# The MLP and the Sobel stage as one program, with the edge channels in three chunks of 128

### What is the reference?

```python
def _layernorm(x, g, b, eps=1e-05):
    m = x.mean(-1, keepdims=True)
    v = ((x - m) ** 2).mean(-1, keepdims=True)
    return (x - m) * jax.lax.rsqrt(v + eps) * g + b
# L0, after the attention gives a (windows of 64 tokens, 192 channels):
m = _layernorm(a, ln2_g, ln2_b)
m = jax.nn.gelu(m @ fc1_w + fc1_b, approximate=False) @ fc2_w + fc2_b + a     # 192 -> 768 -> 192
# L1 on the same image x (2, 192, 112, 112):
sobel_x = [[-1, 0, 1], [-2, 0, 2], [-1, 0, 1]]
sobel_y = [[-1, -2, -1], [0, 0, 0], [1, 2, 1]]
edges = concatenate([depthwise3x3(x, sobel_x), depthwise3x3(x, sobel_y)], axis=1)   # 384 channels
fused = einsum('bchw,oc->bohw', edges, fusion_w) + fusion_b[None, :, None, None]
mu, var = mean and variance of fused over its 192 channels
normed = (fused - mu) * rsqrt(var + EPS) * ln_w[None, :, None, None] + ln_b[None, :, None, None]
x = x + jax.nn.gelu(normed, approximate=False)
# L2 (a ConvNeXt block with a 7x7 depthwise convolution) and L3 (13x13) follow, unchanged here
```

### Which lines change?

`mlp` and `sobel` become one block, so no program end and no meeting of the engines lies between them. The tiles of both sit at fixed offsets in one arena of 62,304 bytes a partition, where Sobel's early tiles overlie MLP tiles that are finished by then. The 384 edge channels are cut into three chunks of 128 instead of four of 96: all of U's first 128 channels, the other 64 of U beside 64 of V, and the last 128 of V. VectorE still makes four edge operations a strip. The bias comes in by a matmul with a left side of ones in float32r, for two blocks at a time, four to a strip; its two rows hold the high part and the rest of the bias. The Sobel weights are loaded at the start of the MLP and centred in its middle. The bias, the U and V rows of strips 0 and 1 and their edges come between the last pieces of the MLP. All of Sobel's loops, and the loop of the MLP's stores, are unrolled in Python. The rest of Sobel's per-strip work is the same as before.

```diff
+class Placed(Scope):
+
+    def __init__(self, nc, tag, base, plan):
+        self.nc, self.tag, self.base, self.plan = nc, tag, base, plan
+
+    def sb(self, name, shape, dtype=F32):
+        return self.nc.alloc_sbuf_tensor_at(f"{self.tag}_{name}", shape, dtype, offset=self.base + self.plan[name])
+
+
+ARENA = 62304
+MLP_PLAN = {"wa_hi": 0, "wa_lo": 3072, "wb_hi": 6144, "wb_lo": 9216, "ha_hi": 12288, "ha_lo": 14336, "hb": 16384, "xn": 18432, "hid": 19968,
+            "w2": 32256, "strips": 36864, "u": 51456, "carry": 55488, "x1": 56384, "b2": 57920, "ident": 58688, "b1": 59200,
+            "gb": 59232, "st": 59264, "live": 59456, "mv": 59584, "ve": 59648, "rs": 59680, "small": 59712}
+SOBEL_PLAN = {"xu": 0, "xm": 4032, "xv": 8512, "bias_r": 12992, "ones_r": 14528, "edge": 15040, "f": 36544, "sq": 58688, "row": 56384,
+              "bias": 57920, "wf": 59744, "mean": 62048, "ss": 62080, "ve": 62144, "rs": 62176, "mhalf": 62240}
...
+    KT, PARTS, REST = 3, 33, C - 128
+    SLAG, OPS, LAG = 5, 4, 4
+    U_ROWS, V_ROWS = 9, 10
+
+    def __init__(self, nc, a, d, X, PS, base):
+        self.nc, self.a, self.d, self.X, self.PS = nc, a, d, X, PS
+        s = Placed(nc, "sobel", base, SOBEL_PLAN)
+        self.wf = s.sb("wf", [128, self.KT, C])
+        self.bias = s.sb("bias", [self.PARTS, C])
+        self.bias_r = s.sb("bias_r", [self.PARTS, 2, C], F32R)
...
+        self.xu = s.sb("xu", [128, 9, HW])
+        self.xm = s.sb("xm", [128, 10, HW])
+        self.xv = s.sb("xv", [128, 10, HW])
+        self.edge = s.sb("edge", [128, 2, self.KT, BX, 128])
+        self.f = s.sb("f", [128, 2, BX, C])
...
+    def load_weights(self, sp):
+        sp.dma_start(self.wf[:, :, :], self.a["L1_conv_fusion_wT"].rearrange("(k p) n -> p k n", p=128)).then_inc(self.q["wloaded"], 16)
+
+    def clear_bias(self, pool):
+        self.nc.gpsimd.memset(self.bias[:, :], 0.0).then_inc(self.q["bzero"], 1)
+
+    def load_bias(self, sp):
+        sp.wait_ge(self.q["bzero"], 1)
+        for at_ in (0, self.PARTS - 1):
+            sp.dma_start(self.bias[at_:at_ + 1, :], self.a["L1_conv_fusion_b"].partition_broadcast(1)).then_inc(self.q["bloaded"], 16)
+
+    def load_rows(self, sp):
+        for i, name in enumerate(("ln_w", "ln_b")):
+            sp.dma_start(self.row[:, i, :], self.a["L1_conv_" + name].partition_broadcast(128)).then_inc(self.q["rloaded"], 16)
+
+    def load(self, sp, t):
+        d, q = self.d, self.q
+        img, first = t.n // BY, t.n % BY * 8
+        u, v = d["u"][img, :, first:first + 9, :], d["v"][img, :, first:first + 10, :]
+        parts = ((self.xu, slice(0, 128), 9, u[0:128]), (self.xm, slice(0, self.REST), 9, u[128:C]),
+                 (self.xm, slice(self.REST, 128), 10, v[0:self.REST]), (self.xv, slice(0, 128), 10, v[self.REST:C]))
+        for i, (tile, rows, lines, src) in enumerate(parts):
+            if t.reached(1):
+                sp.wait_ge(q["edges"], t.n * self.OPS - self.OPS + i + 1)
+            sp.dma_start(tile[rows, 0:lines, :], src).then_inc(self.loaded[i], 16)
...
+    def sync(self, sp, u_stored, v_stored):
+
+        sp.wait_ge(u_stored, 16 * NS * KC)
+        sp.wait_ge(v_stored, 16 * NS * KC + 16)
+        for j in range(2, NS):
+            self.load(sp, Step(0, j, NS))
+            if j >= self.SLAG:
+                self.store(sp, Step(0, j - self.SLAG, NS))
+        for j in range(NS - self.SLAG, NS):
+            self.store(sp, Step(0, j, NS))
+        sp.wait_ge(self.q["stored"], 16 * NS)
...
+    def split_bias(self, dve):
+
+        nc, q = self.nc, self.q
+        low = slice(self.PARTS - 1, self.PARTS)
+        nc.vector.tensor_scalar(self.ones_r[:, :], self.wf[0:self.PARTS, 0, 0:128], 0.0, 1.0, ALU.mult, ALU.add).then_inc(q["bsplit"], 1)
+        for e in range(2):
+            nc.vector.tensor_copy(self.bias_r[:, e, :], self.bias[:, :]).then_inc(q["bsplit"], 1)
+        dve.wait_ge(q["bsplit"], 3)
+        for e in range(2):
+            nc.vector.tensor_tensor(self.bias_r[low, e, :], self.bias[low, :], as_f32(self.bias_r[low, e, :]), ALU.subtract).then_inc(q["bsplit"], 1)
+
+    def edges(self, dve, t, half):
+        nc, q = self.nc, self.q
+        upper, lower = slice(0, self.REST), slice(self.REST, 128)
+        if half == 0:
+            if t.reached(2):
+                dve.wait_ge(q["fused"], t.n * BX - BX)
+            for i, (k, rows, tile) in enumerate(((0, slice(0, 128), self.xu), (1, upper, self.xm))):
+                dve.wait_ge(self.loaded[i], t.n * 16 + 16)
+                nc.vector.tensor_tensor(self.in_blocks(t, k, rows), self.rows8(tile[rows, 0:8, :]), self.rows8(tile[rows, 1:9, :]), ALU.add).then_inc(q["edges"], 1)
+        else:
+            for i, (k, rows, tile) in enumerate(((1, lower, self.xm), (2, slice(0, 128), self.xv))):
+                dve.wait_ge(self.loaded[2 + i], t.n * 16 + 16)
+                nc.vector.tensor_tensor(self.in_blocks(t, k, rows), self.rows8(tile[rows, 2:10, :]), self.rows8(tile[rows, 0:8, :]), ALU.subtract).then_inc(q["edges"], 1)
...
+    def vector(self, dve):
+        nc, q, X = self.nc, self.q, self.X
+        for j in range(2, NS + self.LAG):
+            t = Step(0, j, NS)
+            if t.inside(NS) and t.n > 1:
+                self.edges(dve, t, 0)
...
+                if b.n < 2:
+                    act.wait_ge(v_stored, 16 * (NS - 1 + b.n) * KC + 16)
...
+    def tensor(self, pe):
+        nc, q = self.nc, self.q
+        pe.wait_ge(q["centred"], self.KT)
+        pe.wait_ge(q["bsplit"], 5)
+        for i in range(NS):
+            t = Step(0, i, NS)
+            pe.wait_ge(q["edges"], t.n * self.OPS + self.OPS)
+            if t.reached(2):
+                pe.wait_ge(q["normed"], t.n * BX - BX)
+            for i in range((BX + 1) // 2):
+                n = min(2, BX - 2 * i)
+                nc.tensor.matmul(self.bank(t, i)[:, 0:n, 0:C], self.ones_r[:, :], self.bias_r[:, 0:n, :], start=True, stop=False)
+            for j in range(BX):
+                for k in range(self.KT):
+                    last = nc.tensor.matmul(self.psF(t, j), self.edge[:, t.buf(2), k, j, :], self.wf[:, k, :], start=False,
+                                            stop=(k == self.KT - 1 and (j % 2 == 1 or j == BX - 1)))
+                last.then_inc(q["fused"], 1)
...
-            for img in range(IMG):
-                with sp.Fori(0, BY // 2) as g:
-                    for j in range(2):
-                        for k in range(KC):
-                            done = (g * 2 + (j + img * BY)) * KC + k
-                            sp.wait_ge(q["summed"], done + 1)
-                            sp.dma_start(d["u"][img, k * CH:(k + 1) * CH, bass.ds(g * 16 + 8 * j, 9), :], u[:, :, :]).then_inc(q["u_stored"], 16)
-                            sp.wait_ge(q["smoothed"], done + 1)
-                            sp.wait_ge(q["v_stored"], done * 16 + 16)
-                            sp.dma_start(d["v"][img, k * CH:(k + 1) * CH, bass.ds(g * 16 + (8 * j + 1), 8), :], strip[:, j, k, :, 1:HW + 1]).then_inc(q["v_stored"], 16)
-            sp.wait_ge(q["u_stored"], 16 * NS * KC)
-            sp.wait_ge(q["v_stored"], 16 * NS * KC + 16)
+            edges.load_weights(sp)
+
+            for n_strip in range(NS):
+                img, first = n_strip // BY, n_strip % BY * 8
+                for k in range(KC):
+                    done = n_strip * KC + k
+                    sp.wait_ge(q["summed"], done + 1)
+                    sp.dma_start(d["u"][img, k * CH:(k + 1) * CH, first:first + 9, :], u[:, :, :]).then_inc(q["u_stored"], 16)
+                    if done == (NS - 1) * KC - 1:
+                        edges.load_bias(sp)
+                        sp.wait_ge(n.q["up"], NP * n.BANKS)
+                        edges.load(sp, Step(0, 0, NS))
+                    if done == (NS - 1) * KC:
+                        edges.load(sp, Step(0, 1, NS))
+                    sp.wait_ge(q["smoothed"], done + 1)
+                    sp.wait_ge(q["v_stored"], done * 16 + 16)
+                    sp.dma_start(d["v"][img, k * CH:(k + 1) * CH, first + 1:first + 9, :], strip[:, n_strip % 2, k, :, 1:HW + 1]).then_inc(q["v_stored"], 16)
+                    if done == (NS - 1) * KC:
+                        sp.wait_ge(q["x1t"], NP)
+                        sp.wait_ge(q["kept"], NB)
+                        edges.load_rows(sp)
+            edges.sync(sp, q["u_stored"], q["v_stored"])
...
+                if t.n == NP + 1:
+                    pool.wait_ge(q["biased"], NB)
+                    edges.clear_bias(pool)
             unrolled(NP, LAG, body)
+            edges.gpsimd(pool)
...
-            unrolled(NP, LAG, body, 2)
+            for j in range(2, NP + LAG):
+                body(Step(0, j, U))
+                if j == NP // 2:
+                    edges.centre_weights(dve)
+                if j == NP + 3:
+                    edges.centre_bias(dve)
+                    dve.wait_ge(n.q["up"], NP * n.BANKS)
+                    edges.split_bias(dve)
```

(158 more changed lines are left out.)

161 lines of the change are left out of this document (removed).

### What did one profiled run look like?

How to read it: one execution, slowest core, us unless ns; L and a number is a source line. 1 busy time by engine, 2 the same in 40 slices (tenths; PEclk the granted TensorE clock), 3 DMA queues, 4 the chain that set the end, 5 groups by cost and what they waited for, 6 DMA issues and landing times. The chain is left out here.

```text
span 3565.3 us, 86705 instructions
## 1 busy us (share of the span) xinstructions
PE 3428.0 (96%) x31958; PEld 3318.9 (93%) x31958; DVE 2390.6 (67%) x5936; ACT 1793.8 (50%) x5312; POOL 1064.5 (30%) x1951
## 2 busy tenths in 40 slices
PE   7999999999799999999969979999999899999999
PEld 6888898888699999999969979989999899999999
DVE  5777777777557666767669979979999311125554
ACT  4666666666444444444436656669999100002222
POOL 4333333333244444444325410014444223320000
PEclk9999999999899999999989989999999899999999
DMA  1455666610011121211168865647777788877775
GB/s 36 140 192 193 205 238 233 234 46 24 21 34 50 51 55 46 55 51 51 51 164 258 252 194 188 197 129 197 197 197 197 222 252 254 253 233 228 224 229 174
DMA packets 472785, 556.43 MB, mean 156 GB/s; under 512 B 78259, under 2 KB 331957, under 8 KB 472373
## 3 DMA queue, kind: packets, MB, share of 16 engines
q1 hardware_dynamic: 447028, 531.65, 49.6%
q10 hardware_dynamic: 25344, 19.27, 1.7%
HBM read 392.56 MB, written 271.52 MB: 186 GB/s over the span
## 5 line engine op out<-in xcount | busy, mean ns | idle before, releaser
L1347 PE MATMUL PS<-dw_grid,dw_mats 128*128 128x196 f32 (+1 forms) x3840 | 626.6, 327 | 33.8 <-DVE dw_mats L1279 33.8
L1347 PEld LDWEIGHTS PS<-dw_grid,dw_mats 128*128 128x128 f32 x3840 | 625.7, 192 | 34.4 <-issue 34.4
L1314 ACT ACTIVATE dw_res<-PS,dw_brow 128x196 f32<-128x196 f32 x192 | 81.5, 424 | 699.1 <-PE PS L1347 699.1
L984 PE MATMUL PS<-mlp_w,mlp_hid 128*128 128x192 f32 x2352 | 414.0, 326 | 0.5 <-ACT mlp_hid L796 0.5
L1275 DVE COPY dw_grid<-X 32x392 f32<-32x392 f32 (+1 forms) x480 | 290.2, 605 | 163.7 <-PE PS L1347 149.5
L1574 PEld LDWEIGHTS PS<-gain,down_hid 128*128 128x128 f32 x2352 | 385.2, 191 | 4.3 <-DMA down_hid<-scratch_hid 4.3
L1574 PE MATMUL PS<-gain,down_hid 128*128 128x192 f32 x2352 | 385.5, 328 | 3.9 <-DMA down_hid<-scratch_hid 3.9
L984 PEld LDWEIGHTS PS<-mlp_w,mlp_hid 128*128 128x128 f32 x2352 | 378.3, 190 | 0.8 <-ACT mlp_hid L796 0.8
L796 ACT ACTIVATE mlp_hid<-PS,mlp_b 128x256 f32<-128x256 f32 x588 | 247.0, 471 | 111.9 <-PE PS L787 111.9
L1190 PE MATMUL PS<-sobel_wf,sobel_edge 96*128 96x192 f32 (+1 forms) x1568 | 260.2, 328 | 29.4 <-DVE sobel_edge L1125 29.3
L1190 PEld LDWEIGHTS PS<-sobel_wf,sobel_edge 96*128 96x128 f32 (+1 forms) x1568 | 257.4, 191 | 32.2 <-issue 31.3
(11 more groups left out here) (218 smaller groups left out, 9272.5 us busy)
## 6 DMA issues: line engine op xcount, KB each, us to landing
scratch_hid<-hid_hid SPq DMA_DIRECT2D x196, 384.0 KB, 3.8
down_hid<-scratch_hid SPq DMA_DIRECT2D x196, 384.0 KB, 4.1
scratch_wide<-scratch_taps SPq DMA_DIRECT2D x64, 960.0 KB
dw_raw<-scratch_wide SPq DMA_DIRECT2D x96, 640.0 KB, 4.4
scratch_wide<-scratch_taps SPq DMA_DIRECT2D x64, 768.0 KB
dw_raw<-scratch_wide SPq DMA_DIRECT2D x96, 512.0 KB, 3.4
sobel_xv<-scratch_v SPq DMA_DIRECT2D x56, 420.0 KB, 5.4
scratch_u<-mlp_u SPq DMA_DIRECT2D x56, 378.0 KB, 3.0
```

The lines of the kernel that those rows point to most:

```text
L984: last = nc.tensor.matmul(psD[i], hid[:, p.buf(2), m, i * 128:(i + 1) * 128], w2[:, m, :], start=(m == 0), stop=(m == MC - 1))
L1347: last = nc.tensor.matmul(dst[:, :, ys, :], m, src, start=(i == 0), stop=(i == len(steps) - 1))
```

### How long did it take before?

| quantity | before |
|---|---|
| time, median of 3 | 3563.32 us |
| the profiled execution's own time | 3567.07 us |
| its span in the profile | 3565.3 us |
| TensorE busy in the span | 3428.0 us (96%) |
| VectorE busy | 2390.6 us (67%) |
| ScalarE busy | 1793.8 us (50%) |
| GpSimd busy | 1064.5 us (30%) |
| L1190, Sobel's matmuls | 1568 records, 260.2 us |
| L984, the MLP's down matmuls | 2352 records, 414.0 us |

### What happened to the run time?

The edit hardly moved the run time (-0.2%).

The changed kernel takes 3556.85 us, the median of 10 runs (3548.99 to 3562.47), beside 3563.25 us (3558.15 to 3568.13, 10 runs) for the kernel before. The ratio is 0.998, with a 95% interval of 0.9972 to 0.9988: 6.4 us less, where 28 were forecast. The profiled execution has a span of 3556.6 us, 8.7 less than before.

The account below looks back on a forecast made before the run. The prediction took VectorE, at 8.6 us a strip, to bound the steady Sobel strips after the change. Seam 16, strips 11 and end 1 made 28 us off 3563.3, so 3535 us, range 3523 to 3550.

Parts of the forecast that it names:

- The seam: Between the MLP's last V store and Sobel's first strips: with TensorE's idle time cut, strip 5 comes some 16 us earlier.
- TensorE gets free, VectorE becomes the limit: In the steady Sobel strips: TensorE goes from 9.2 to about 7.4 us a strip, and VectorE limits at 8.6 us.
- I count 11 us for 22 strips: Steady Sobel strips: at most 0.6 us less each, of which DMA may keep some; 11 us less over 22.
- The other side: Delayed MLP tail, transfers queued before edges, TensorE's clock falling, strips over 9.5 us: about 3572 us; chance of slower 0.03.
- The end of the stage: At the end of Sobel: the last strip's shorter matmuls gain 1 to 2 us, entered in the sum as 1.

### Why was the prediction wrong?

**The main cause.** The change gained 17.1 us at the seam between the MLP and the Sobel stage and lost 6.1 us in the 22 steady strips behind it (from strip 5's first edge operation to strip 27's, 202.9 us before and 209.0 after), where it was to gain 11. With three chunks TensorE isn't the limit any more and VectorE could go at 8.78 us a strip. But the loop has too little slack for that pace, and three delays stand in it. The loads of U's rows, with which a strip's edge operations begin, are queued behind the 672 KB store of X. GpSimd's power of -0.5, which makes the reciprocal root of the variances, takes 5.1 us instead of 1.5 in some strips, which makes the GELU late. And TensorE, which now pauses, loses its full clock behind some of the longer pauses and then takes 9.5 to 11.2 us for a strip of 7.9. Together they make 209.0 us of 22 x 8.78 = 193.2. Moving only the store behind the next strip's first two loads brought the 22 strips to 197.3 us and the kernel to 0.9941 of the time before: that one order brought back 11.7 of the 15.8 us. Filling TensorE's pause with three matmuls a strip gave 7.0 us, leaving out the power 5.3, and all three together 15.2. The single amounts overlap, since a late load or a slow power is what makes many of the pauses; of the 11.7 us only 5.3 were waits for loads. Each amount is read from one profiled execution.

**The seam: right.** Strip 5's edges were forecast 16 us earlier. On the span's clock they came 11.9 us earlier, but the MLP ended 5.2 us later, 4.4 of which arose in the attention stage, whose code is the same. From the MLP's last transposes to strip 5's edges the kernel took 52.1 us instead of 69.2, so the gain is 17.1 us. With the three chunks in a program of their own behind the MLP's end the same stretch took 64.8 us, so 4.4 us of it came with the chunks and 12.7 with the joining. Taking 5.2 us off for the late MLP, the last V store came at 1814.2 (forecast 1815) and strip 2's edges at 1821.7 (forecast 1823).

**TensorE gets free, VectorE becomes the limit: right in kind, off in size.** A strip of TensorE was to take 7.4 us and takes 7.9. The four bias matmuls hold TensorE for 0.8 us (estimated 0.6), the other 42 for 7.1; the forecast's own terms, 42/56 of 9.2 us and 0.6, add to 7.5. The busy share of VectorE was taken as its pace, 8.6 us, but the fastest periods are 8.78. In the trace before, the edge operations of a strip start 1.01 us apart and the first follows the affine one after 1.47 us; after the change the two of V follow at 1.59 and 1.12 us. That the pace was 0.18 us above the forecast because the middle chunk is split over the partitions is argued only. The 0.18 us are 4 us over 22 strips, so even without a wait they could have given 202.9 less 193.2, or 9.7 us.

**"I count 11 us for 22 strips": the step that failed.** The strips lost 6.1 us instead. The step took the longer of two engines' busy times for the pace of a loop. With the engines at 7.9 and 8.78 us, each wait on the round through ScalarE, GpSimd and the DMA queue counts as soon as it exceeds the little slack. The 5.1 us powers were there before, too, in every second strip, and cost nothing while TensorE's 9.2 us covered them: it was busy for 202.7 of the 202.9 us. The forecast expected the DMA share to rise to 0.93 and took that as a risk of rate. It fell to 0.79, and with the store moved, the pause filled and the power left out the strips ran at VectorE's pace with a share of 0.88; the risk was one of order.

**The other side.** The forecast named it: queued transfers, short pauses, a fallen clock, a strip over 9.5 us. The pace came to 9.50 us, 209.0 over 22. The slow power wasn't in it. The forecast put 3572 us on that and little chance, and let the same case delay the MLP's tail as well, so that nothing of the seam was left. The seam's gain doesn't hang on the pace. The two parts had to be put together crosswise: the seam's 17 us less the strips' 6 are 11, and that is what stands between the MLP's first transposes and the convolution (1148.1 us before, 1136.7 after).

**The end of the stage, from the last strip's edges to the convolution: right.** Forecast 1 us less, measured 1.3.

**What stays open.** The stretch with changed code is 11.4 us shorter, the medians differ by 6.4. In the eight profiles the MLP starts between 960.1 and 968.4 us, with equal code ahead of it; the one profile of the kernel before is at 960.3, at the low end. Whether the changed programs make the attention stage slower or one profile is too few to tell wasn't tried. Nor is it known why the kernel with only the store moved has the best median (21.5 us under the kernel before; 20.3 with all three causes away) though its strips take 3.5 us more. The seam alone, with four chunks, wasn't tried either: the edge tile would take 7,168 bytes a partition more (28,672 instead of 21,504) in an arena that is laid out full.

### What carries over to other kernels?

Taking work from the engine that sets the pace gives a loop the pace of the next engine only if every round through the others has slack at that pace. So look at the lateness that the slow engine had been hiding: transfers in one queue in front of what is needed next, and operations whose duration varies. Put a store behind the loads that the next step waits for first. And when the last cause of a loss is sought, take several away together as well as one by one; the single gains here added to 24 us of a loss of 15.8, and two remedies together, the moved store and the filled pause, were worse than the moved store alone (3552.07 and 3546.88 us).

### What did the runs show of the hardware?

- The granted clock of TensorE fell behind pauses of 1.3 to 2.4 us between strips of 7.9 us; in the changed kernel TensorE was busy for 87.8 of the 100 us from 1900 to 2000. A strip hit by it took 1.6 to 3.3 us longer. Equal pauses, of 1.6 us, did and did not bring it, and with three more matmuls in the pause it did not fall in any of 23 strips.
- One GpSimd operation on 128 by 7 elements took mostly 1.51, 2.18 or 5.11 us, by where it fell against VectorE's two-input operations. With the store moved and the pause filled it alternated between 1.51 and 5.11 over all 22 strips.
- A loop of five engines can lock into one of several repeating patterns. With only the store moved it left, in the one execution profiled, a cycle of three periods (8.78, 9.53 and 9.7 us) at strip 12 for 8.78 us without exception.
